# A pre-LN attention and ternary feed-forward block: V weights loaded apart, x added on VectorE, w2 centred ahead of the down products

## The edit

`w_qkv` is handed over as two tensors, `w_qk` and `w_v`, and v's weights get tiles and loads of their own, 4 pairs each. The first tile's x is added on VectorE (`x1_first`) in place of a product with the identity. The down products take weights whose mean over the hidden axis has been subtracted (`w2_centre`), and `subtract_mean` with its inputs is gone. The orders of calls on ScalarE, VectorE, GpSimd (one call) and TensorE are written anew.

```diff
             for n, (a, z) in enumerate(W_PIECES):
-                sp.dma_start(w_sb[:, a:z], w_qkv[:, a:z]).then_inc(w_loaded[n], 16)
+                sp.dma_start(w_sb[:, a:z], w_qk[:, a:z]).then_inc(w_loaded[n], 16)
+                if n >= 2:
+                    half = slice((n - 2) * HALF, (n - 1) * HALF)
+                    sp.dma_start(wv_sb[:, half], w_v[:, half]).then_inc(wv_loaded[n - 2], 16)
...
             normalise(11)
+            w2_scale(0)
             normalise(12)
...
-            w2_scale(0)
             ln2_power(0)
...
             def v_high(half):
-                act.wait_ge(w_loaded[half + 2], 16)
-                nc.scalar.copy(w_hi[:, a:z, 2], w_sb[:, a:z, 2]).then_inc(v_w_hi, 1)
+                act.wait_ge(wv_loaded[half], 16)
+                nc.scalar.copy(wv_hi[:, a:z], wv_sb[:, a:z]).then_inc(v_w_hi, 1)
...
             w_high(1, 1)
+            w_high(2, 0)
             q_first()
-            w_high(2, 0)
             w_high(2, 1)
             v_high(0)
...
             def w2_rows():
                 dve.wait_ge(w2_summed, 1)
-                nc.vector.tensor_copy(gain_row[:], ps_w2[:, 0:E])
                 nc.vector.tensor_tensor(bias_row[:], ps_w2[:, E:2 * E], b2_row, ALU.add).then_inc(rows_ready, 1)
+            def w2_centre():
+                dve.wait_ge(w2_gained, 2)
+                dve.wait_ge(w2_summed, 1)
+                nc.vector.scalar_tensor_tensor(out=w2_centred[:], in0=ps_w2[:, 0:E].unsqueeze(1).to_broadcast([P, HC, E]),
+                                               scalar=-1.0 / HID, in1=w2_scaled[:, 0], op0=ALU.mult,
+                                               op1=ALU.add).then_inc(w2_centred_ready, 1)
...
             def ln2(f):
                 dve.wait_ge(x1_made, PAIRS * (f + 1))
-                nc.vector.bn_stats(stats2[:, f], ps_x1[f]).then_inc(ln2_step, 1)
+                if f == 0:
+                    nc.vector.tensor_tensor(x1_first[:], ps_x1[0], x_sb[:, 1], ALU.add).then_inc(x_added, 1)
+                    dve.wait_ge(x_added, 1)
+                nc.vector.bn_stats(stats2[:, f], x1_of[f]).then_inc(ln2_step, 1)
...
-            def subtract_mean(f):
-                dve.wait_ge(mean_ready, f + 1)
-                dve.wait_ge(down_made, HC * (f + 1))
-                nc.vector.scalar_tensor_tensor(out=centred[:, f], in0=gain_row[:], scalar=neg_mean[:, f:f + 1],
-                                               in1=ps_down[f], op0=ALU.mult, op1=ALU.add).then_inc(centred_ready, 1)
             def output(f):
-                dve.wait_ge(centred_ready, f + 1)
-                nc.vector.scalar_tensor_tensor(out=y[:, f], in0=centred[:, f], scalar=r3[:, f:f + 1],
+                dve.wait_ge(down_made, HC * (f + 1))
+                nc.vector.scalar_tensor_tensor(out=y[:, f], in0=ps_down[f], scalar=r3[:, f:f + 1],
                                                in1=x_bias[:, f], op0=ALU.mult, op1=ALU.add).then_inc(y_ready, 1)
...
             k_first()
+            q_low(2)
             qk_copy(1)
-            q_low(2)
             v_low(0)
             mask_and_max(0)
...
             norm_h(1)
+            affine_h(1)
+            w2_centre()
             w2_rows()
-            affine_h(1)
             residual(0)
+            residual(1)
             ln3(0)
-            residual(1)
-            subtract_mean(0)
+            ln3(1)
             output(0)
-            ln3(1)
-            subtract_mean(1)
             output(1)
...
-            def add_x(f):
-                t = QT - 1 - f
-                if f == 0:
-                    pe.wait_ge(inv_scale_ready, 1)
-                else:
-                    pe.wait_ge(scores_masked, 2 * (PAIRS + 4))
-                nc.tensor.matmul(ps_x1[f], ident[:], x_sb[:, t], start=True, stop=False)
+            def add_x():
+                pe.wait_ge(scores_masked, 2 * (PAIRS + 4))
+                nc.tensor.matmul(ps_x1[1], ident[:], x_sb[:, 0], start=True, stop=False)
...
             def down(f, c):
-                pe.wait_ge(w2_gained, 2)
+                pe.wait_ge(w2_centred_ready, 1)
...
-                nc.tensor.matmul(ps_down[f], gT[:, f, c, 0:P], w2_scaled[:, 0, c], start=c == 0,
+                nc.tensor.matmul(ps_down[f], gT[:, f, c, 0:P], w2_centred[:, c], start=c == 0,
                                  stop=c == HC - 1).then_inc(down_made, 1)
...
             gram(0, 0)
+            transpose_h(1)
             gram(0, 1)
-            transpose_h(1)
             gram(0, 2)
             gram(0, 3)
-            down(0, 0)
-            down(0, 1)
             up(1, 0)
             up(1, 1)
             up(1, 2)
             up(1, 3)
-            down(0, 2)
-            down(0, 3)
+            down(0, 0)
             gram(1, 0)
             gram(1, 1)
             gram(1, 2)
             gram(1, 3)
+            down(0, 1)
+            down(0, 2)
+            down(0, 3)
             down(1, 0)
...
```

More of the change, by code:

```diff
@@ L17, with build_block @@
 MASKED = 0.7 * 3.4028234663852886e38
-def build_block(nc, x, w_qkv, w_out, w_ffn, columns, out):
+def build_block(nc, x, w_qk, w_v, w_out, w_ffn, columns, out):
     S, E = x.shape
-    _, PAIRS, _, PD = w_qkv.shape
+    _, PAIRS, _, PD = w_qk.shape
     D = PD // 2
@@ L65, in build_block @@
         xT_lo = sb("xT_lo", [P, S], F32R)
-        w_sb = sb("w_sb", [P, PAIRS, 3, PD])
-        w_hi = sb("w_hi", [P, PAIRS, 3, PD], F32R)
-        w_lo = sb("w_lo", [P, PAIRS, 3, PD], F32R)
+        w_sb = sb("w_sb", [P, PAIRS, 2, PD])
+        w_hi = sb("w_hi", [P, PAIRS, 2, PD], F32R)
+        w_lo = sb("w_lo", [P, PAIRS, 2, PD], F32R)
+        wv_sb = sb("wv_sb", [P, PAIRS, PD])
+        wv_hi = sb("wv_hi", [P, PAIRS, PD], F32R)
+        wv_lo = sb("wv_lo", [P, PAIRS, PD], F32R)
         wo_sb = sb("wo_sb", [P, PAIRS, E])
@@ L93, in build_block @@
         w2_total = sb("w2_total", [P, 2, E])
-        gain_row = sb("gain_row", [P, E])
+        w2_centred = sb("w2_centred", [P, HC, E])
         bias_row = sb("bias_row", [P, E])
@@ L99, in build_block @@
         r2 = sb("r2", [P, QT])
+        x1_first = sb("x1_first", [P, E])
         x_bias = sb("x_bias", [P, QT, E])
@@ L107, in build_block @@
         r3 = sb("r3", [P, QT])
-        neg_mean = sb("neg_mean", [P, QT])
-        centred = sb("centred", [P, QT, E])
         y = sb("y", [P, QT, E])
@@ L137, in build_block @@
         ps_x1 = [bank[6][:, 0:P], bank[0][:, 0:P]]
+        x1_of = [x1_first[:], ps_x1[1]]
         ps_hT = [bank[6][:, P:2 * P], bank[7][:, 0:P]]
@@ L149, in build_block @@
         w_loaded = [sem(f"w_loaded{n}") for n in range(len(W_PIECES))]
+        wv_loaded = [sem(f"wv_loaded{n}") for n in range(2)]
         wo_loaded = sem("wo_loaded")
@@ L192, in build_block @@
         rows_ready = sem("rows_ready")
-        mean_ready = sem("mean_ready")
-        centred_ready = sem("centred_ready")
+        w2_centred_ready = sem("w2_centred_ready")
+        x_added = sem("x_added")
         ln2_step = sem("ln2_step")
@@ L265, in v_low @@
                 pool.wait_ge(v_w_lo, half)
-                nc.gpsimd.tensor_tensor(w_lo[:, a:z, 2], w_sb[:, a:z, 2], w_hi[:, a:z, 2].bitcast(F32),
+                nc.gpsimd.tensor_tensor(wv_lo[:, a:z], wv_sb[:, a:z], wv_hi[:, a:z].bitcast(F32),
                                         ALU.subtract).then_inc(v_w_lo, 1)
@@ L403, in _ @@
             w_high(3, 0)
+            v_high(1)
             w_high(3, 1)
-            v_high(1)
             exponential(1, 0)
             exponential(1, 1)
-            probsT_copy(0)
             weight_sum(0)
             exponential(2, 0)
-            probsT_copy(1)
+            probsT_copy(0)
             exponential(2, 1)
-            weight_sum(1)
             exponential(3, 0)
             exponential(3, 1)
+            weight_sum(1)
+            probsT_copy(1)
             exponential(4, 0)
@@ L420, in _ @@
             exponential(6, 0)
+            exponential(6, 1)
             probsT_copy(2)
+            exponential(7, 0)
             probsT_copy(3)
-            exponential(6, 1)
-            exponential(7, 0)
             exponential(7, 1)
@@ L427, in _ @@
             exponential(8, 1)
+            probsT_copy(4)
             exponential(9, 0)
             exponential(9, 1)
+            exponential(10, 0)
             probsT_copy(5)
-            probsT_copy(4)
-            exponential(10, 0)
             exponential(10, 1)
@@ L435, in _ @@
             probsT_copy(6)
+            probsT_copy(7)
             exponential(11, 1)
@@ L438, in _ @@
             exponential(12, 1)
-            probsT_copy(7)
             exponential(13, 0)
             exponential(13, 1)
+            probsT_copy(8)
             exponential(14, 0)
-            probsT_copy(8)
             exponential(14, 1)
+            probsT_copy(9)
             exponential(15, 0)
-            probsT_copy(9)
             exponential(15, 1)
@@ L536, in v_low @@
                 dve.wait_ge(v_w_hi, half + 1)
```

(89 more changed lines are left out.)

## The program it belongs to

```python
# per core: x is (256, 128); H = 16 heads of D = 64; hidden = 512
n   = layernorm(x)
q, k, v = split(n @ w_qkv)                       # per head
p   = softmax(mask(q @ k.T / sqrt(64)))          # causal
x1  = x + sum_over_heads((p @ v) @ w_out)
h   = layernorm(layernorm(x1)) * g1 + b1_        # two norms in a row
h   = gelu(h @ ternary(w1).T + b1)
h   = layernorm(h) * g2 + b2_                    # over 512
out = x1 + h @ ternary(w2).T + b2
# ternary(w) = clip(round(w / m), -1, 1) * m,  m = mean(abs(w))
```

## The kernel as it stood

| | |
|---|---|
| time, median of 3 (lowest to highest) | 51.65 us (51.57 to 56.94) |
| the profiled execution | 51.56 us, its slowest core's span 49.5 us |
| spans of the 8 cores | 48.7 to 49.5 us, granted TensorE clock 0.996 to 1.000 |
| busy: PE / VectorE / ScalarE / GpSimd | 88% / 72% / 62% / 53% of the span |
| chain that ended last, by engine | PE 69%, DMA 14%, VectorE 4%, ScalarE 3% |
| chain, by line | w_qkv load 14%, L770 12%, L785 12%, L759 10%, L806 8%, L836, L846 and L830 4% each |
| DMA in the slices from 5 to 9 us | 163, 293, 316, 285 GB/s |

### Its profile

One profiled execution on the slowest core, in us unless ns is written; L12 is line 12 of the kernel. 1 busy time (PEld: TensorE's weight loads), 2 busy tenths in 40 slices (PEclk: granted clock), 3 DMA queues, 4 the chain that ended last, 5 costly groups with the idle time before them and its releaser, 6 DMA issues.

```text
span 49.5 us, 1216 instructions; the slowest of 8 cores (48.7 to 49.5 us)
## 1 busy us (share of the span) xinstructions
PE 43.7 (88%) x384; PEld 38.1 (77%) x384; DVE 35.5 (72%) x148; ACT 30.7 (62%) x101; POOL 26.5 (53%) x42
## 2 busy tenths in 40 slices
PE   0899999596999999999999999999999999999500
PEld 0899894284858998687999898989888896999300
DVE  0053967379999999999497997988984744856620
ACT  3600550727994979799999999999089107171000
POOL 4705330140499956297807987660999994040400
PEclk9999999999999999999999999999999999999998
DMA  0494799999300000000000000000000000000101
GB/s 0 112 205 98 163 293 316 285 336 337 136 2 0 0 0 13 7 0 7 0 0 0 0 13 0 0 0 0 0 0 0 13 0 0 0 0 0 53 1 52
DMA packets 1573, 3.02 MB, mean 61 GB/s; under 512 B 160, under 2 KB 1056, under 8 KB 1568
## 3 DMA queue, kind: packets, MB, share of 16 engines
q1 hardware_dynamic: 1568, 2.96, 20.6%
HBM read 2.83 MB, written 0.13 MB: 60 GB/s over the span
## 4 chain that ended last, share of the span: by engine, by line
PE 69%; DMA 14%; DVE 4%; SPq 3%; issue 3%; ACT 3%; DVEq 0%
DMA w_sb<-w_qkv 14%; PE bank L770 12%; PE bank L785 12%; PE bank L759 10%; PE bank L806 8%; PE bank L836 4%; PE bank L846 4%; PE bank L830 4%; PE bank L745 3%; PE bank L736 2%; PE bank L737 2%; PE bank L738 2%; PE bank L746 2%; PE bank L747 2%; SPq L226 2%
## 5 line engine op out<-in xcount | busy, mean ns | idle before, releaser
L273 POOL TENSOR_TENSOR probs<-probs,inv_total 128x512 f32<-128x512 f32 (+1 forms) x16 | 13.6, 865 | 9.2 <-DVE inv_total L520 9.1
L368 ACT ACTIVATE probs<-probs,neg_max 128x256 f32<-128x256 f32 (+1 forms) x32 | 14.3, 453 | 1.5 <-DVE neg_max L513 1.5
L513 DVE CUSTOM_DVE_ANT_0 probs<-bank,mask 128x256 f32<-128x256 f32 (+1 forms) x32 | 9.8, 348 | 0.7 <-PE bank L759 0.6
L770 PE MATMUL bank<-ident,probs 128*128 128x128 f32 x48 | 7.5, 279 | 0.0
L759 PE MATMUL bank<-qk 64*128 64x256 f32 (+1 forms) x64 | 6.6, 340 | 0.2 <-DVE qk L504 0.2
L770 PEld LDWEIGHTS bank<-ident,probs 128*128 128x128 f32 x48 | 5.4, 141 | 1.3 <-issue 0.5
L368 ACT ACTIVATION_READ_ACCUMULATOR probs<-probs,neg_max 128x1 f32 x32 | 6.3, 196 | 0.0
L785 PE MATMUL bank<-probsT,v_sb 128*64 128x128 f32 x96 | 6.1, 277 | 0.0
L852 PE MATMUL bank<-ident 128*128 128x128 f32 x24 | 4.7, 370 | 1.4 <-POOL ident L240 1.4
L340 ACT ACTIVATE w_hi<-w_sb 128x128 fp32r<-128x128 f32 (+2 forms) x8 | 2.9, 407 | 4.9 <-DMA w_sb<-w_qkv 4.9
L759 PEld LDWEIGHTS bank<-qk 64*128 64x128 f32 x64 | 4.6, 186 | 1.6 <-DVE qk L504 0.6
(11 more groups left out here) (92 smaller groups left out, 81.3 us busy)
## 6 DMA issues: line engine op xcount, KB each, us to landing
w_sb<-w_qkv SPq DMA_DIRECT2D x1, 768.0 KB, 8.4
wo_sb<-w_out SPq DMA_DIRECT2D x1, 512.0 KB, 9.4
wf_sb<-w_ffn SPq DMA_DIRECT2D x1, 512.0 KB, 10.2
w_sb<-w_qkv SPq DMA_DIRECT2D x2, 192.0 KB, 4.0
w_sb<-w_qkv SPq DMA_DIRECT2D x1, 384.0 KB, 6.7
x_sb<-x SPq DMA_DIRECT2D x1, 128.0 KB, 2.1
out<-y SPq DMA_DIRECT2D x2, 64.0 KB, 1.7
col_sb<-columns SPq DMA_DIRECT2D x1, 71.0 KB, 9.4
```

The lines of the kernel that those rows point to most:

```text
L273: nc.gpsimd.tensor_tensor(p_, p_, inv_total[:, s].unsqueeze(2).to_broadcast([P, 2, keys(s)]), ALU.mult).then_inc(probs_ready, 1)
L368: nc.scalar.activation(p_, p_, ACT.Exp, bias=neg_max[:, s, h:h + 1], scale=-1.0, accum_out=total[:, s, h:h + 1]).then_inc(exp_done, 1)
L513: nc.vector.tensor_tensor_reduce(out=probs[:, s, h, 0:k], in0=ps_score[s][h], in1=mask[:, 2 * P - k:], scale=1.0, scalar=MASKED, op0=ALU.a ...
L770: last = nc.tensor.transpose(ps_T[c][:, o:o + P], probs[:, s, h, kt * P:(kt + 1) * P], ident[:])
```

## On the chip

The edit cost 9.5% of the run time.

| | before | changed |
|---|---|---|
| time, median | 51.69 us | 56.55 us |
| ratio, changed to before | | 1.0949, 95% interval 1.0903 to 1.0994 |
| the profiled execution | 51.56 us | 56.60 us |
| spans of the 8 cores | 48.7 to 49.5 us | 52.3 to 54.5 us |
| granted TensorE clock of the cores | 0.996 to 1.000 | 1.000, 0.998, 1.000, 0.968, 1.000, 0.968, 0.968, 1.000 |

The kernel is 9.5% slower. Each time is the median of all executions of a kernel, while a ratio leaves out those in which one die was over 1% longer than the other at a lower clock, or that took over 1.5% more than the kernel's fastest, so the two need not agree exactly. The page after, of its slowest core (core 5): busy times, the slices of the span, and the DMA issues (tensors, count, KB, median us from issue to landing).

What follows compares the result with a forecast made beforehand. It took TensorE as the bound from 12.39 us to the last down product, with weight loads ahead and VectorE and the store behind. 0.5 + 0.22 + 0.48 = 1.2 us, 1.1 counted: 51.65 - 1.1 = 50.55 us, range 49.9 to 51.5.

Steps and rivals of the forecast that it cites:

- The third piece is smaller, so it comes earlier, for 0.5 us.: Start: weight pieces without v are 256 KB smaller, some 0.8 us at about 300 GB/s, of which 0.5 us was counted.
- The gain expected from smaller pieces: Start: 0.5 us of some 0.8 us was to come through, as v's own part lands no earlier.
- The rival: Start to down products: third piece no earlier, q copy and first scores wait until 9.3, centring holds down products; 52.6 us; slower: 0.07.
- The new orders keep TensorE fed about as well.: Middle: the rewritten orders of calls were to leave TensorE as busy as before, with no time gained or lost.
- The sum on VectorE is beside the chain.: Middle: adding the first tile's x on VectorE was to cost the chain nothing.
- The 0.22 us of TensorE saved: Middle: one product with the identity leaves TensorE's part of the chain, a gain of 0.22 us.
- The subtraction at the end goes, 0.48 us.: End: the subtraction after the last down product, 0.36 us and some 0.12 of handing over, goes; gain 0.48 us.
- The centring fitted: Last stage: centring 512 columns, at most 1.08 us, was to fit under the gram and up products, down products moved behind.

## Afterwards

### Why the prediction was wrong

The kernel became 9.5% slower (56.55 us against 51.69), 4.9 us by the ratio. The main cause is two things that make each other worse. The first is the layout of the loads: taken apart, q and k lie in memory in rows of 8,192 bytes in place of 12,288, and with such rows the third piece of weights comes late. The second is the new orders of calls, with a tile moved to SBUF: they lose time by themselves, and they lose more when the piece is late.

| ratio to the kernel before | rows 8,192 apart | rows 12,288 apart |
|---|---|---|
| loads apart, orders of before | 1.0235 | 0.9981 |
| the changed kernel, new orders | 1.0949 | 1.0323 |

With the rows put 12,288 bytes apart again, and not one instruction changed, the changed kernel took 53.45 us: 3.2 of the 4.9 us were gone. In the old orders the same rows cost 1.3 us. The rest of the change cost 1.8 us with good rows (2.2 with the loads joined, ratio 1.0422) and 3.7 with bad ones; with the tile in PSUM, the old orders and good rows, all three ideas of the change together took 51.46 us, ratio 0.9981 (0.9949 to 1.0013). So the rows alone cost 1.3 us, the rest alone 1.8, and some 1.9 us come only with both. Part of that is the clock: with bad rows and the old orders two of five executions, with cores at a granted clock of 0.96 to 0.97, took 55.05 and 55.65 us and are outside the 1.0235 (1.0168 to 1.0302), while in the changed kernel every execution had such a core. The trace points to the first q copy, put behind the third piece, and to the clock, both below; no run put back that copy alone.

- **The third piece is smaller, so it comes earlier, for 0.5 us.** This is the step that failed. It priced the load by its bytes at about 300 GB/s. The piece became smaller, and ScalarE started on it at 8.87 to 10.72 us where it had started at 8.07 to 8.96. Between 3.75 and 7.5 us the slowest core (core 5) moved 45 to 66 GB/s with its DMA engines 70 to 85% busy; with padded rows the same core moved 108 to 270. The loads apart alone, in the old orders, cost 1.2 us by the ratio, in place of a gain of 0.5. That this comes from the distance of the rows and not from the smaller packets is shown, as padding alone, with the same 1861 packets, removes it (the padding also moves the tensors behind `w_qk`, which was not tested by itself); why 8,192 is bad (all cores and all DMA engines meeting in a few places of memory, say) is not. The Trainium skill, in "DMA: Bandwidth & Descriptors", section "Latency and other measured facts", tells of row pitches at powers of two, with 207 GB/s at 512 KiB and 103 at 4 MiB, and of full rate again after padding by 4 KiB; it calls the mechanism an inference. The trace agrees that padding a power-of-two pitch by 4 KiB brings the rate back, at the far smaller pitch of 8 KiB.
- **The gain expected from smaller pieces depends on what waits next.** With loads apart, padded rows and old orders the time was the same as before (0.9981, 0.9954 to 1.0008): six of the eight cores then wait for v's own piece (0.93 us on core 2), ahead of the first product with v. The prediction named this and still counted 0.5 us. In the new orders a gain of that size is there: the changed kernel took a ratio of 1.0323 (1.0276 to 1.0370) with the loads apart and good rows, and 1.0422 (1.0375 to 1.0469) with the loads joined, 0.5 us more. That the figure agrees with the forecast is luck, as it is taken from a kernel that is slower than the one before.
- **The rival was of the right kind and too small.** It let the first q copy wait behind the third piece until 9.3 us, for 52.6 us in all. The copy came at 9.2 to 11.0 us. The rival took "no earlier" as the worst a smaller load could do.
- **The clock, not in the prediction.** On the slowest core TensorE was idle for 2.86 us, worked for some 2 us at the full clock, and was then granted 0.50, the 1.2 GHz level, from 14 to 16 us; a pass of 256 columns took 0.21 us of the chain in place of 0.12. What it cost is an estimate from the cores. From the start on the third piece to the first weighing, core 0, whose clock stayed at 1.000, took 18.79 us; the slowest core, 5, took 19.54, and cores 3 and 6 took 20.30 and 20.27. That is 0.75 us on the core that sets the time, and 1.5 on the other two.
- **"The new orders keep TensorE fed about as well."** Wrong, by some 1.1 us even with good rows. From the first product with v to the first weighing it took 14.78 us in place of 14.1 to 14.3, with rows of either kind: the low part of q's last piece now runs beside GpSimd's low part of k (1.70 us in place of 1.08) and the second copy of v waits behind it. From there to the first up product 0.63 us are left when the SBUF tile is out of the account, 0.1 of them the sum of x on VectorE; there the ternary weights of w1 (1.44 us for 512 columns beside GpSimd, 0.74 before) now stand straight ahead of the first norm and of a copy that the output projection needs. These two rows are a reading of the trace; only the new orders and the SBUF tile together, 1.8 us with good rows, were measured by runs.
- **"The sum on VectorE is beside the chain."** Wrong. Its result went to SBUF, and the normalisation that reads it took 1.28 us in place of 0.41, ending 0.1 us behind a GpSimd operation. With only that tile back in PSUM it took 0.40 us, the stretch from the first weighing to the first up product was 0.89 us shorter on every core, and the ratio went from 1.0949 to 1.0707. The Trainium skill, "SBUF — State Buffer", section "Who interferes with whom", says that VectorE and GpSimd share a pair of SBUF ports as an exclusive lock, which a scalar operation between SBUF tiles can need; by that rule, the trace agrees (1.28 us, and 0.40 with a PSUM input). The 0.22 us of TensorE saved did not show either: with the sum in PSUM and the old orders that stretch took 13.59 us, 0.1 more than before; the sum's 0.29 us stand ahead of the norm there, which is the likely reason.
- **The subtraction at the end goes, 0.48 us.** Right in mechanism and size: from the last down product to the end of the span the cores took 2.43 to 2.51 us in place of 2.85 to 3.05, the slowest 2.46 in place of 3.03. But the stage ahead of it grew from 6.46 to 6.79 us. The centring fitted (0.68 us, done 0.47 us ahead of its reader, as forecast, in the kernel with all three ideas and the old orders); moving the down products from ahead of the up products left TensorE waiting twice, some 0.18 us each time (the transpose took 0.29 us of the chain in place of 0.11, the second tile's up products 1.07 in place of 0.89). Net gain, some 0.25 us on the slowest cores.

### What to carry to other kernels

When a tensor is cut in two for the sake of smaller loads, look at the distance between its rows first: a piece a third smaller was ready at 8.9 to 10.7 us in place of 8.1 to 9.0 because the rows had become 8,192 bytes apart, and padding them took one line. A term for a load that is priced by bytes needs the rate of the new layout; if no row has it, the range must hold the case that it is several times slower. Do not change a load and the order of the work behind it in one step without a run of each alone: here the rows cost 1.3 us by themselves, the rest 1.8, and both together 4.9. And a VectorE operation moved from PSUM to SBUF has to be priced beside what GpSimd does at that moment, above all where a copy for TensorE stands behind it.

### What the runs showed of the hardware

- Rows 8,192 bytes apart: 45 to 66 GB/s on core 5 between 3.75 and 7.5 us; the same packets with rows 12,288 apart: 108 to 270 GB/s.
- Over the same 3.75 us all cores are slower with rows 8,192 apart, and four much more: 50 to 61 GB/s on cores 0, 3, 5 and 6 and 128 to 160 on the others in the changed kernel, 56 to 62 and 113 to 134 on the same cores with the loads apart alone; 176 to 231 in the kernel before, 150 to 238 with padded rows.
- The slow loads fell in two patterns. Four cores of the changed kernel (0, 3, 5, 6) could use the first two pieces at 3.7 to 4.9 us and the third at 9.6 to 10.7; the other four the first at 5.5 to 6.1, the second at 8.2 to 8.6 and the third at 8.9 to 9.3.
- A 128x128 VectorE normalisation, input in SBUF, beside a GpSimd sum of two SBUF tiles: 1.28 us; input in PSUM beside the same: 0.40 us.
- Idle times of TensorE of 1.87, 2.17 and 2.86 us ahead of the first scores (cores 3, 6 and 5) were followed by a stretch at a granted clock of 0.50; one of 2.00 us on core 0 was not. The length of that gap alone does not tell which core loses its clock.
